# Expert stage of a four-layer kernel: gate weights spread by transfers from memory, the linear half clipped on ScalarE

**Trace summary.** One profiled execution on the slowest core, in us unless ns is written; L12 is line 12 of the kernel. 1 busy time (PEld: TensorE's weight loads), 2 busy tenths in 40 slices (PEclk: granted clock), 3 DMA queues, 4 the chain that ended last, 5 costly groups with the idle time before them and its releaser, 6 DMA issues.

```text
span 1723.5 us, 24906 instructions
## 1 busy us (share of the span) xinstructions
PE 1330.5 (77%) x8064; PEld 857.6 (50%) x8064; DVE 1326.4 (77%) x2727; ACT 646.2 (37%) x1071; POOL 230.4 (13%) x243
## 2 busy tenths in 40 slices
PE   2577888787436369999999569999989999976670
PEld 1244545444225234444444327677667677664560
DVE  6888888887878769999989788767857867854547
ACT  1156665654223233333333214433433433423440
POOL 3600000000012100000000121021111111201530
PEclk9689999998557669999999679999999999988895
DMA  6000000000000000000000000000000000000200
GB/s 185 1 1 1 2 1 0 0 0 0 0 0 0 9 10 18 20 21 18 23 18 14 1 0 1 2 0 0 0 1 1 1 0 0 0 1 0 74 24 24
DMA packets 24527, 20.42 MB, mean 12 GB/s; under 512 B 3054, under 2 KB 20763, under 8 KB 24475
## 3 DMA queue, kind: packets, MB, share of 16 engines
q1 hardware_dynamic: 24474, 19.74, 3.8%
HBM read 18.65 MB, written 1.05 MB: 11 GB/s over the span
## 4 chain that ended last, share of the span: by engine, by line
PE 55%; DVE 21%; issue 15%; ACT 5%; POOL 2%; DVEq 0%; SPq 0%; DMA 0%; POOLq 0%; ACTq 0%
PE psum L1852 10%; PE psum L1420 6%; PE psum L1403 3%; PE psum L1405 3%; PE psum L1404 3%; DVE l_QA L520 3%; PE psum L1797 2%; PE psum L1833 2%; PE psum L1834 2%; PE psum L1786 2%; PE psum L1810 2%; PE psum L1787 2%; PE psum L1408 2%; POOL rstd L377 2%; DVE st L362 1%
## 5 line engine op out<-in xcount | busy, mean ns | idle before, releaser
L377 POOL TENSOR_TENSOR rstd<-ve,mhalf 128x2 f32<-128x2 f32 (+3 forms) x58 | 55.6, 959 | 1409.9 <-DVE ve L368 1409.9
L520 DVE TENSOR_REDUCE l_QA<-psum 128x1 f16<-128x512 f32 x288 | 190.7, 687 | 35.8 <-PE psum L753 35.5
L1740 ACT ACTIVATE l_PT<-psum 128x512 f32<-128x512 f32 x192 | 112.0, 596 | 189.5 <-PE psum L1834 188.4
L1852 PEld LDWEIGHTS psum<-l_V,l_PT 128*128 128x128 f32 x1536 | 176.5, 192 | 7.8 <-issue 3.8
L1852 PE MATMUL psum<-l_V,l_PT 128*128 128x65 f32 x1536 | 177.7, 273 | 0.0
L636 ACT ACTIVATE l_PT<-psum 128x1024 f32<-128x1024 f32 x128 | 131.6, 1028 | 91.5 <-PE psum L811 90.9
L753 PE MATMUL psum<-l_KT,l_QT 128*128 128x512 f16 x288 | 113.9, 398 | 56.5 <-DVE l_QA L520 49.9
L1455 ACT ACTIVATE e_fg<-psum,eb1T 128x512 f32<-128x512 f32 x128 | 88.0, 687 | 171.1 <-PE psum L1405 171.1
L1637 DVE TENSOR_REDUCE l_nm<-psum 128x1 f32<-128x768 f32 x144 | 130.2, 950 | 26.8 <-PE psum L1811 24.5
L1420 PE MATMUL psum<-e_a,e_wT 128*128 128x512 f32 x258 | 131.6, 591 | 0.0
L1484 DVE TENSOR_SCALAR e_l<-psum,eb1T 128x512 f32<-128x512 f32 x128 | 96.1, 751 | 27.7 <-PE psum L1405 26.0
(11 more groups left out here) (398 smaller groups left out, 2640.1 us busy)
## 6 DMA issues: line engine op xcount, KB each, us to landing
e_wn<-in_L_ffn_w SPq DMA_DIRECT2D x33, 128.0 KB, 2.0
l_m<-in_mask_Bx1xSxS_if SPq DMA_DIRECT2D x8, 512.0 KB, 3.3
e_wn<-in_L_ffn_w SPq DMA_DIRECT2D x33, 64.0 KB, 1.8
padb<-in_mask_BxS_ik SPq DMA_DIRECT2D x1, 1024.0 KB
out<-X SPq DMA_DIRECT2D x2, 512.0 KB, 3.2
X<-in_x SPq DMA_DIRECT2D x1, 896.0 KB, 11.3
Wkv<-in_L_xattn_Wkv SPq DMA_DIRECT2D x1, 512.0 KB
CT<-in_ctx SPq DMA_DIRECT2D x1, 256.0 KB, 2.8
```

What stands on the lines that cost most here:

```text
L520: dve.tensor_reduce(QA[:, u, n % QT, n // QT, NEGMAX:NEGMAX + 1], bk(4 + n % 2), AX.X, ALU.max, negate=True).then_inc(S["l0_max"], 1)
L1740: act.activation(PT2[:, h % 2, 2 * k:2 * k + 2, :], bk(n % 2).rearrange("p (k q) -> p k q", q=SQ), ACT.Exp).then_inc(S["l2_P"], 1)
L1852: ins = pe.matmul(bk(2 + c % 2)[:, at:at + HD2 + 1], PT2[:, h % 2, t, j * P:(j + 1) * P], V2[:, u, t, h, :], start=(t == 0), stop=(t == KB ...
```

**Starting point.**

| what | value |
|---|---|
| time, median of 3 | 1722.82 us (1719.13 to 1723.73) |
| the profiled execution's own time; its span | 1725.3 us; 1723.5 us |
| busy over the span: TensorE, VectorE, ScalarE, GpSimd | 1330.5, 1326.4, 646.2, 230.4 us |
| the stretch 700 to 800 us, inside the expert loop: TensorE, VectorE, ScalarE busy | 100.00, 90.22, 33.51 us |
| the same stretch: granted TensorE clock; DMA share | 1.00; 0.06 |
| the stretch 600 to 634 us, ahead of the loop: TensorE, VectorE, ScalarE busy; clock | 14.30, 24.30, 12.39 us; 0.50 |
| first and last gate matmul of the loop start at | 633.6 and 952.3 us |

**Task.**

```python
def _swiglu(h):
    glu = jnp.minimum(h[..., ::2], LIMIT)                 # LIMIT = 7
    lin = jnp.clip(h[..., 1::2], -LIMIT, LIMIT)
    return glu * jax.nn.sigmoid(ALPHA * glu) * (lin + 1.0)  # ALPHA = 1.702
t = _rmsnorm(x, norm_scale)
g = t @ gate_w.T + gate_b
tf = t.reshape(-1, H)
gf = g.reshape(-1, E)                                     # E = 32, H = F = 128
vals, idx = jax.lax.top_k(gf, K)                          # K = 4
w = jax.nn.softmax(vals, axis=-1)
combine = jnp.zeros((T, E)).at[jnp.arange(T)[:, None], idx].add(w)
h1 = jnp.einsum('th,efh->tef', tf, w1) + b1               # interleaved: glu, linear
h = _swiglu(h1)
hw = h * combine[:, :, None]
out = jnp.einsum('tef,ehf->th', hw, w2) + combine @ b2
return x + out.reshape(B, S, H)
```

**Modification.** The gate weights are no longer spread by TensorE. The transposed `combT` is stored to a tensor in memory, and each expert's row is read back by a transfer that repeats it over 128 partitions into one of two halves of `e1_C` (2048 fp32 values a partition, 1 MB a transfer). SyncE issues that transfer for expert e+2 when the last unit of expert e has had its gate product, and after it the weight loads of expert e+2. The three-part bf16 split, the one-hot matrix and their transposes and copies are dropped. The gate half has two PSUM banks in turn, the linear half one.

The linear half z + b is clipped on ScalarE by two rectifiers: r = relu(8 - (z + b)) with the constant folded into the bias, then v = relu(14 - r), and VectorE uses v + (1 - 7). VectorE first multiplies the capped gate half by the spread weights (`e1_cg`), then forms the product of the two halves (`e1_a`).

```diff
@@ -117,7 +117,8 @@
         eb1T = sb("eb1T", [P, 2, E1])
         eb2 = sb("eb2", [E1, D])
         iota_e = sb("iota_e", [P, E1])
-        sel1 = sb("sel1", [3 * E1, E1], BF16)
+        c14 = sb("c14", [P, 1])
+        comb_d = nc.dram_tensor("comb_rows", (E1, B * SQ), F32, kind="Internal").ap()
         Wq2 = sb("Wq2", [P, H2 * HD2])
         Wkv2 = sb("Wkv2", [P, 2 * H2 * HD2])
...
@@ -223,11 +224,7 @@
                                pattern=[[P, QT], [-1, SQ]], channel_multiplier=1).then_inc(S["consts"], 1)
             pool.iota(iota_e[:], pattern=[[1, E1]], base=0, channel_multiplier=0,
                       allow_small_or_imprecise_dtypes=True).then_inc(S["consts"], 1)
-            pool.memset(sel1[:], 0.0).then_inc(S["sel1"], 1)
-            for k in range(3):
-                pool.wait_ge(S["sel1"], k + 1)
-                pool.affine_select(out=sel1[:], in_=sel1[:], compare_op=ALU.not_equal, fill=1.0, base=-E1 * k,
-                                   pattern=[[-1, E1]], channel_multiplier=1).then_inc(S["sel1"], 1)
+            pool.memset(c14[:], 2 * LIMIT).then_inc(S["c14"], 1)
 
             own = Tally(S["tern_pool"], 3 * len(names5))
             own.at(0)
...
@@ -301,7 +298,8 @@
             own.step(dve, dve.tensor_scalar(sc8p[:], sc8[:, 0:1], sc8[:, 1:2], None, ALU.mult))
             own.step(dve, round8(dve, own, f8[0][:], f8[1][:], k8q[:]))
             own.step(dve, dve.tensor_scalar(eb1[:].rearrange("e (f r) -> e f r", r=2)[:, :, 1],
-                                            eb1[:].rearrange("e (f r) -> e f r", r=2)[:, :, 1], 1.0, None, ALU.add))
+                                            eb1[:].rearrange("e (f r) -> e f r", r=2)[:, :, 1], -1.0, LIMIT, ALU.mult,
+                                            ALU.add))
             own.end()
 
         def wmean_vector(dve):
...
@@ -1175,8 +1173,7 @@
         tTh = sb("e1_tTh", [P, B * SQ], F16, at=e1)
         tTl = sb("e1_tTl", [P, B * SQ], F16, at=e1)
         combT = sb("e1_combT", [E1, B * SQ], at=e1)
-        CB = sb("e1_CB", [3 * E1, B * SQ], BF16, at=e1)
-        sel = sb("e1_sel", [3 * E1, E1, P], BF16, at=e1)
+        e1_C = sb("e1_C", [P, 2, B * SQ], at=e1)
 
         G1 = 4
         T4, N4 = G1 * QT, G1 * SQ
...
@@ -1196,16 +1193,15 @@
         e1_s = sb("e1_s", [P, T4], at=e1)
         e1_ck = sb("e1_ck", [P, T4, TOPK, E1], at=e1)
         e1_comb = sb("e1_comb", [P, T4, E1], at=e1)
-        e1_res = sb("e1_res", [P, T4, E1], at=e1)
-        e1_cs = sb("e1_cs", [P, T4, 3, E1], BF16, at=e1)
         wn1 = sb("e1_wn1", [P, 2, 2, D], at=e1)
         wn2 = sb("e1_wn2", [P, 2, F1], at=e1)
         wTh = sb("e1_wTh", [P, 2, 2, P], F16, at=e1)
         wTl = sb("e1_wTl", [P, 2, 2, P], F16, at=e1)
         wT2 = sb("e1_wT2", [P, 2, P], at=e1)
         e1_fg = sb("e1_fg", [P, 2, CH], at=e1)
-        e1_l = sb("e1_l", [P, 2, CH], at=e1)
-        e1_u = sb("e1_u", [P, 2, CH], at=e1)
+        e1_r = sb("e1_r", [P, 2, CH], at=e1)
+        e1_v = sb("e1_v", [P, 2, CH], at=e1)
+        e1_cg = sb("e1_cg", [P, 2, CH], at=e1)
         NA = 4
         e1_a = sb("e1_a", [P, NA, CH], at=e1)
         e1_oT = sb("e1_oT", [P, B * SQ], at=e1)
...
@@ -1279,12 +1275,7 @@
                 own.step(dve, dve.tensor_tensor(e1_ck[:], e1_ck[:], e1_e[:].unsqueeze(3).broadcast_to(spread), ALU.mult))
                 if i > 0:
                     dve.wait_ge(S["e1_combt"], i)
-                own.step(dve, dve.tensor_reduce(e1_comb[:], e1_ck[:].rearrange("p t k e -> p t e k"), AX.X, ALU.add))
-
-                own.step(dve, dve.tensor_copy(e1_cs[:, :, 0, :], e1_comb[:]))
-                own.step(dve, dve.tensor_tensor(e1_res[:], e1_comb[:], e1_cs[:, :, 0, :], ALU.subtract))
-                own.step(dve, dve.tensor_copy(e1_cs[:, :, 1, :], e1_res[:]))
-                dve.tensor_tensor(e1_cs[:, :, 2, :], e1_res[:], e1_cs[:, :, 1, :], ALU.subtract).then_inc(S["e1_comb"], 1)
+                dve.tensor_reduce(e1_comb[:], e1_ck[:].rearrange("p t k e -> p t e k"), AX.X, ALU.add).then_inc(S["e1_comb"], 1)
 
             for i in range(B // G1):
                 norms(i)
...
@@ -1295,8 +1286,6 @@
         def e1a_scalar(act):
             act.preload_act_table(ACT.Exp)
             act.wait_ge(S["x"], 3 * B)
-            act.wait_ge(S["sel1"], 4)
-            act.activation(sel[:], sel1[:].unsqueeze(2).broadcast_to([3 * E1, E1, P]), ACT.Copy).then_inc(S["e1_sel"], 1)
 
             def tokens(i):
                 act.wait_ge(S["e1_tt"], i + 1)
...
@@ -1315,8 +1304,8 @@
 
             def weights(i):
                 act.wait_ge(S["e1_combt"], i + 1)
-                act.activation(combT[:, N4 * i:N4 * (i + 1)], psum[0:E1, 0:2, :].rearrange("p a n -> p (a n)"), ACT.Copy)
-                act.activation(CB[:, N4 * i:N4 * (i + 1)], bk(7).bitcast(BF16)[0:3 * E1, :], ACT.Copy).then_inc(S["e1_combT"], 1)
+                act.activation(combT[:, N4 * i:N4 * (i + 1)], psum[0:E1, 0:2, :].rearrange("p a n -> p (a n)"),
+                               ACT.Copy).then_inc(S["e1_combT"], 1)
 
             for i in range(B // G1):
                 tokens(i)
...
@@ -1346,9 +1335,7 @@
                 if i > 0:
                     pe.wait_ge(S["e1_combT"], i)
                 for j in range(T4):
-                    pe.transpose(psum[0:E1, j // 4, (j % 4) * P:(j % 4 + 1) * P], e1_comb[:, j, :], ident[:])
-                    ins = pe.transpose(bk(7).bitcast(BF16)[0:3 * E1, j * P:(j + 1) * P],
-                                       e1_cs[:, j, :, :].rearrange("p c e -> p (c e)"), identb[:])
+                    ins = pe.transpose(psum[0:E1, j // 4, (j % 4) * P:(j % 4 + 1) * P], e1_comb[:, j, :], ident[:])
                 ins.then_inc(S["e1_combt"], 1)
 
             for i in range(B // G1):
...
@@ -1369,10 +1356,21 @@
                 sp.dma_start(wn1[:, u], e1_).then_inc(S[f"e1_w{u}"], 16)
                 sp.dma_start(wn2[:, u], e2_).then_inc(S[f"e1_w{u}"], 16)
 
+            def spread(u, row):
+                sp.dma_start(e1_C[:, u, :], row.broadcast_to([P, B * SQ])).then_inc(S[f"e1_C{u}"], 16)
+
             for u in range(2):
                 load(u, w1_d[u], w2_d[u])
+            for i in range(B // G1):
+                sp.wait_ge(S["e1_combT"], i + 1)
+                sp.dma_start(comb_d[:, N4 * i:N4 * (i + 1)], combT[:, N4 * i:N4 * (i + 1)]).then_inc(S["e1_cd"], 16)
+            sp.wait_ge(S["e1_cd"], 16 * (B // G1))
+            for u in range(2):
+                spread(u, comb_d[u:u + 1, :])
             with sp.Fori(0, E1 // 2 - 1) as i:
                 for u in range(2):
+                    sp.wait_ge(S["e1_cg"], NCH * (2 * i + u + 1))
+                    spread(u, comb_d[bass.ds(2 * i + 2 + u, 1), :])
                     sp.wait_ge(S["e1_wt"], 2 * i + u + 1)
                     load(u, w1_d[bass.ds(2 * i + 2 + u, 1)].rearrange("a f r h -> (a f) r h"),
                          w2_d[bass.ds(2 * i + 2 + u, 1)].rearrange("a h f -> (a h) f"))
...
@@ -1394,19 +1391,17 @@
             def inner(i, n):
 
                 u, c = n // NCH % 2, n % NCH
-                expert, t = (2 * i + n // NCH) % E1, slice(c * CH, (c + 1) * CH)
+                t = slice(c * CH, (c + 1) * CH)
                 if c == 0:
                     pe.wait_ge(S["e1_wl"], 2 * i + n // NCH + 1)
-                for k, bank, ready, used in ((0, 4, "e1_G", "e1_fg"), (1, 5, "e1_L", "e1_l")):
-                    if n > 0:
-                        pe.wait_ge(S[used], i * UNITS + n)
+                if n > 1:
+                    pe.wait_ge(S["e1_fg"], i * UNITS + n - 1)
+                for k, bank, ready in ((0, 4 + n % 2, "e1_G"), (1, 6, "e1_L")):
+                    if k == 1 and n > 0:
+                        pe.wait_ge(S["e1_r"], i * UNITS + n)
                     pe.matmul(bk(bank), wTh[:, u, k, :], tTh[:, t], start=True, stop=False)
                     pe.matmul(bk(bank), wTh[:, u, k, :], tTl[:, t], start=False, stop=False)
                     pe.matmul(bk(bank), wTl[:, u, k, :], tTh[:, t], start=False, stop=True).then_inc(S[ready], 1)
-                if n > 0:
-                    pe.wait_ge(S["e1_u"], i * UNITS + n)
-                pe.matmul(bk(6), sel[:, bass.ds(expert, 1), :].rearrange("k a m -> k (a m)"), CB[:, t], start=True,
-                          stop=True).then_inc(S["e1_C"], 1)
 
             flip(0, 0)
             for c in range(NCH):
...
@@ -1416,7 +1411,7 @@
             def outer(i, n):
 
                 u, a = n // NCH % 2, n % NA
-                pe.wait_ge(S["e1_a"], i * UNITS + n + 2)
+                pe.wait_ge(S["e1_a"], i * UNITS + n + 3)
                 pe.matmul(bk(n % NCH), wT2[:, u, :], e1_a[:, a, :], start=False, stop=True,
                           skip_group_check=True).then_inc(S["e1_out"], 1)
 
...
@@ -1448,13 +1443,18 @@
             weights(0, 0)
             with act.Fori(0, E1 // 2) as i:
                 for n in range(UNITS):
-                    u = n // NCH
-                    act.wait_ge(S["e1_G"], i * UNITS + n + 1)
```

(38 more changed lines are left out.)

**Outcome.** Change in run time: +0.61%.

| | before | after |
|---|---|---|
| time, median of 6 runs each | 1723.28 us (1719.13 to 1726.12) | 1734.81 us (1729.2 to 1736.88) |
| ratio to before | | 1.0061, 95% interval 1.004 to 1.0082 |
| profiled execution; its span | 1725.3 us; 1723.5 us | 1729.2 us; 1727.4 us |
| busy over the span: TensorE, VectorE, ScalarE | 1330.5, 1326.4, 646.2 us | 1306.7, 1225.2, 812.5 us |

What follows compares the result with a forecast made beforehand. The prediction took TensorE as the expert stage's limit before, and ScalarE's 9.1 us plus 1.6 us waiting for weights after: 10.7 us an expert against 9.8, some 27 us lost over 30 experts. It forecast 1747 us, 1708 to 1790.

Steps and rivals of the forecast that it cites:

- the direction: Whole kernel: the change makes it slower, chance 0.69, against 0.23 for faster and 0.08 for within 0.3%.
- TensorE's relief and ScalarE's load nearly balance: Expert loop, throughput alone: TensorE falls to 8.9 us an expert, ScalarE rises to about 9.1 us, saving 0.7 us.
- the late weights idle ScalarE: Expert loop: weights queued behind the 1 MB spread arrive late, so ScalarE stands idle 1.6 us an expert, never regained.
- The size of the wait: Each expert: weights land at about 5.7 us, ScalarE's work less 0.7 us of transposes covers 4.1 us, leaving 1.6 us idle.
- the forecast's rate: Spread and weight loads: 295 KB/us from two older transfers, so 1 MB lands in about 5.0 us, weights at about 5.7 us.
- The sum: Expert loop: 9.1 + 1.6 = 10.7 us an expert in place of 9.8, some 27 us lost over 30 experts.
- Ahead of the loop: Before the expert loop: two stores and two spreads added, VectorE's three-part split dropped; taken as even, perhaps a few us lost.
- The other side: Expert loop: weights land within 4 us, the 0.7 us gain an expert stands, time about 1702 us; chance of faster 0.23.

**Why the direction was right and the size was not.**

**The main cause: the weight loads came to stand behind the spread and behind what it waits for.** In the changed kernel SyncE waits for an expert's last gate product (VectorE's capped gate half times the spread gate weights), issues the 1 MB spread, and only then loads the weights of the expert after next, which TensorE is to transpose two units later. With these loads put ahead of that wait and everything else kept, the kernel took 1688.26 us in place of 1734.81 us, against 1723.28 us before the change. So the queue's order cost 46.6 us, and what the change does otherwise gained 35.0 us. In the faster order the weights landed 4.0 us after their issue, hardly sooner than the 4.3 us of the changed kernel, since they went out behind the spread of the expert before; but they were issued an expert earlier, in one expert 11.38 us ahead of their use in place of 4.48 us. The size of the spread has its part: cut to a quarter, with the order unchanged, it left the kernel at 1692.39 us. The Trainium skill says, in "DMA: Bandwidth & Descriptors", section "Queues, rings and completion order", that the descriptors of one queue are consumed in ring order on each DMA engine. The traces fit that: 128 KB of weights landed in 4.3 us behind 1 MB, in 2.7 us behind 256 KB, and in 2.0 us before the change.

**That TensorE's relief and ScalarE's load nearly balance, and save 0.7 us an expert: right, the saving a little low.** The forecast put an expert at 9.1 us without waiting, from ScalarE's work. With the loads first it took 8.94 us against 9.82 us before: 0.88 us saved. ScalarE was then busy 95.76 us of 100 and TensorE 100.00 us; which of the two sets the 8.94 us is not shown. A unit's three activations start 0.63, 0.72 and 0.73 us apart, 2.08 us in all, where 0.69 us each was forecast. The weight copies cost less than the 0.66 us of their durations: from the start of a second rectifier to the next gate activation it is 0.73 us, and 1.14 us with both copies in between.

**That the late weights idle ScalarE, and nothing gives it back: right.** ScalarE waited 1.09 us an expert for the transposed weights, and 0.19 us more for the first gate half behind the transposes. Taking one of ScalarE's three activations away left an expert at 10.42 us (10.37 with it) and the time at 1732.9 us in one run, and lengthened ScalarE's waits instead. Cutting the spread to a quarter removed the wait at 1692.39 us, with the order unchanged.

**The size of the wait: mis-sized; this is the step that failed.** The forecast reckoned 5.7 us from the gate product to the weights' arrival, from two older transfers (128 KB in 2.0 us, 512 KB in 3.3 us) that gave 295 KB/us, and so 1.6 us of idling. Measured over 30 experts, it was 5.48 us on average from the end of the gate product (5.29 us from the spread's issue), the transposes needed 0.59 us and not 0.7, and ScalarE had 4.96 us of work and not 4.8: 5.48 + 0.59 - 4.96 = 1.11 us, where the trace shows 1.10 us. By the time an expert gained when the wait was removed, it cost 1.43 us. So the forecast's 1.6 us was too much by either measure; three small errors of 0.1 to 0.2 us went the same way. That 5.7 us came so near was luck, since its rate was wrong: with the spread cut to 256 KB the weights came 1.38 us sooner for 768 KB less, about 555 KB/us. At that rate the 1 MB and 192 KB take an estimated 2.2 us, where the forecast's rate gave 4.1 us; the rest of the 5.48 us is then 3.3 us, where the forecast had 1.6 us. The two errors nearly cancelled. The Trainium skill's "SBUF — State Buffer", section "The DMA setup-cost knee", fits a transfer as about 2 us plus its bytes at 436 GB/s; for 1 MB and 192 KB together that is an estimate of 4.9 us. The measured 5.29 us from the spread's issue lies midway between that and the forecast's 5.7 us.

**The sum.** Forecast: 9.1 + 1.6 = 10.7 us an expert, 0.9 us over the 9.8 us before, 27 us in all. Measured: 8.94 + 1.43 = 10.37 us, 0.55 us over 9.82 us, 16.6 us over 30 experts. Of the 1.43 us that the late weights cost, 1.10 and 0.19 us are the two waits of ScalarE; the rest was not traced. Each of the two terms was about 0.17 us too long, the pace as much as the wait; their difference from the old pace is small, so the loss came out too large by 10 us. The time was 1734.81 us, 11.5 us over before where about 24 us were forecast. The forecast's own terms give about 1750 us; its 1747 us stands 3 us lower without a step for it.

**Ahead of the loop: called even, perhaps a little lost; it was a little gained.** From the stage's first normalisation to VectorE's first product of the two halves took 54.8 us before and 50.2 us after: the three-part split and its copies are gone, and the wait of VectorE for its first spread was 4.1 us. 16.6 us for 30 experts less 4.6 us would make 12.0 us for the stage, and it grew by 14.5 us; where the other 2.5 us went, before or after the steady loop, was not traced.

**The other side, weights landing within 4 us and a time near 1702 us:** it did not occur with the full spread (4.90 us from the spread's issue at the least). With a quarter of it the weights were there after 3.91 us on average, and the kernel took 1692.39 us.

**What to carry to other kernels.**

When a transfer is added to a queue that already carries a prefetch, ask what the new transfer waits for: every later transfer of that queue inherits the wait, here for an expert's last gate product, and the size of what it stands behind. Put the transfer whose buffer comes free first at the front: the same traffic in the other order was worth 46.6 us. A load still took 4.0 us to land there, but it was issued an expert earlier. When no engine is full in a loop, follow the idle time of each back to one source before counting busy time: here 2.0 us an expert on TensorE led to 1.09 us on ScalarE, and taking an activation off ScalarE left the time where it was (1732.9 us, one run).

**What the runs showed of the hardware.**

- One 8 KB row of memory, read into each of 128 partitions, landed as 1 MB in 4.7 us (median of 32; 4.3 to 6.6 us), only 1.4 us later than a 2 KB row spread in the same way (3.3 us). The row is read from memory for every partition: the page's HBM read went from 18.65 MB before to 52.21 MB after, 33.56 MB more, and the 32 spreads are 33.55 MB.
- In the changed kernel's loop (700 to 800 us) TensorE was busy 88.94 us of 100 with a gap in every expert, 2.0 us of waiting weight loads each, and its granted clock stayed at 1.00, the 2.4 GHz level.
- A Relu from SBUF took 721 ns where the one from PSUM took 687 ns at the same 128x512 elements; back to back, the three activations of a unit start 0.63 to 0.73 us apart.
